# Sums and products with V taken quarter by quarter in the last two attention items of each cross phase

**Trace summary.** One profiled execution on the slowest core, in us unless ns is written; L12 is line 12 of the kernel. 1 busy time (PEld: TensorE's weight loads), 2 busy tenths in 40 slices (PEclk: granted clock), 3 DMA queues, 4 the chain that ended last, 5 costly groups with the idle time before them and its releaser, 6 DMA issues.

```text
span 429.8 us, 15267 instructions; the slowest of 8 cores (423.0 to 429.8 us)
## 1 busy us (share of the span) xinstructions
PE 386.5 (90%) x5954; PEld 317.2 (74%) x5954; DVE 272.7 (63%) x966; ACT 209.4 (49%) x525; POOL 83.7 (19%) x164
## 2 busy tenths in 40 slices
PE   8889999799999999899999999687899986879997
PEld 7657777688766777679999899565667865657686
DVE  6678888647778788852552523678665448875642
ACT  6335555445445555355656566354352542443354
POOL 5322222202212222110000200111220131221210
PEclk9889999979969999989999999999898999997999
DMA  4544445201434556200000100111220022221100
GB/s 102 117 114 94 102 102 140 91 2 24 92 88 117 148 127 175 78 2 2 2 2 7 32 20 21 37 40 40 50 64 3 2 58 57 52 63 40 38 4 24
DMA packets 61634, 25.49 MB, mean 59 GB/s; under 512 B 50555, under 2 KB 57212, under 8 KB 61564
## 3 DMA queue, kind: packets, MB, share of 16 engines
q1 hardware_dynamic: 60732, 24.26, 23.2%
q10 hardware_dynamic: 832, 0.26, 0.3%
HBM read 10.08 MB, written 0.26 MB: 24 GB/s over the span
## 4 chain that ended last, share of the span: by engine, by line
issue 71%; POOL 14%; PE 11%; DVE 2%; ACT 1%; ACTq 0%; POOLq 0%; DVEq 0%
POOL RSTD L496 5%; POOL PARTS L507 4%; POOL XB L502 4%; PE OB L1538 2%; PE T L1524 2%; PE A L1336 1%; PE A L1387 1%; PE MB L1514 1%; POOL GATE L577 1%; PE MB L1336 1%; PE OB L1504 1%; PE A L1363 1%; ACT PT L1202 0%; DVE XN L625 0%; PE A L1392 0%
## 5 line engine op out<-in xcount | busy, mean ns | idle before, releaser
L674 DVE TENSOR_REDUCE NEGM<-S 128x4 f32<-128x308 f32 (+1 forms) x144 | 79.8, 574 | 10.0 <-PE S L1447 6.5
L496 POOL TENSOR_TENSOR RSTD<-VE,NHALF 128x1 f32<-128x1 f32 x55 | 30.2, 549 | 175.6 <-DVE VE L619 175.6
L1147 ACT ACTIVATE PTC<-T 77x512 f32<-77x512 f32 x72 | 40.6, 591 | 47.2 <-PE T L1467 46.2
L1147 ACT ACTIVATE PT<-T 128x512 f32<-128x512 f32 x72 | 40.1, 594 | 38.7 <-PE T L1482 21.2
L681 DVE RECIPROCAL REC<-OB 128x128 f32<-128x128 f32 x36 | 34.4, 956 | 35.9 <-PE OB L1504 35.9
L507 POOL TENSOR_TENSOR PARTS<-QK,PARTS 128x256 bf16<-128x256 f32 x36 | 24.1, 670 | 155.9 <-ACT PARTS L1189 155.9
L1462 PE MATMUL T<-QKS 64*77 64x128 bf16 (+1 forms) x448 | 42.0, 224 | 2.9 <-ACT PTC L1147 2.0
L1202 ACT ACTIVATE PT<-T,COL 128x128 f32<-128x128 f32 x112 | 32.0, 369 | 21.5 <-PE T L1524 21.5
L1467 PE MATMUL T<-MT,PICK 64*77 64x128 bf16 (+1 forms) x448 | 40.2, 219 | 0.0
L1437 PE MATMUL S<-QKS 64*128 64x77 bf16 (+1 forms) x448 | 35.6, 214 | 4.6 <-DVE NEGM L674 3.7
L1538 PE MATMUL OB<-W,PT 128*128 128x128 f32 x264 | 35.7, 278 | 2.4 <-ACT PT L1202 1.7
(11 more groups left out here) (170 smaller groups left out, 723.1 us busy)
## 6 DMA issues: line engine op xcount, KB each, us to landing
QKS<-PARTS SPq DMA_DIRECT2D x212, 64.0 KB, 2.1
W<-weights SPq DMA_DIRECT2D x31, 256.0 KB, 3.6
X<-x SPq DMA_DIRECT2D x1, 320.0 KB, 3.6
ROW<-rows SPq DMA_DIRECT2D x1, 320.0 KB, 3.1
TILE<-tiles SPq DMA_DIRECT2D x1, 320.0 KB, 2.7
QKS<-PARTS ACTq DMA_DIRECT2D x4, 64.0 KB, 2.3
ROW<-rows SPq DMA_DIRECT2D x1, 256.0 KB, 2.8
out<-X SPq DMA_DIRECT2D x4, 64.0 KB, 1.5
```

The lines of the kernel that those rows point to most:

```text
L496: nc.gpsimd.tensor_tensor(RSTD[:, p:p + 1], VE[:, p:p + 1], NHALF[:, :], ALU.pow).then_inc(sem["x_rstd"], 1)
L674: nc.vector.tensor_reduce(NEGM[:, it.n % 2, u % 2, u // 2:HH:2], S_BANK[u % 2][:, 0:4 * it.keys].rearrange("p (h k) -> p h k", h=4), AX.X, ...
L1147: nc.scalar.activation(probs(it)[0:it.keys, 4 * u:4 * u + 4, :].rearrange("p h s -> p (h s)"), T_BANK[u % 2][0:it.keys, :], ACT.Exp, scale ...
```

**Starting point.**

- time, median of 3 runs: 431.8 us (431.35 to 432.14)
- span of the profiled execution, slowest core (6): 429.8 us
- spans of the eight cores: 423.0 to 429.8 us
- mean granted TensorE clock, core 6; highest of all cores: 0.956; 0.980
- busy on core 6: TensorE, VectorE, ScalarE, GpSimd: 386.5, 272.7, 209.4, 83.7 us

**Reference program.**

```python
x = _layernorm(tgt, n2_g, n2_b)
tgt = tgt + _mha_cross(x, memory, ca_in_w, ca_in_b, ca_out_w, ca_out_b)
...
scores = jnp.einsum('bhqd,bhkd->bhqk', q, k) / jnp.sqrt(jnp.float32(Dh))
p = jax.nn.softmax(scores, axis=-1)
out = jnp.einsum('bhqk,bhkd->bhqd', p, v).transpose(0, 2, 1, 3).reshape(B, S, D)
return out @ out_w.T + out_b
```

**Change tried.** In the branch `last_two`, the eight zero matmuls ahead of `turn_x` are gone. The sums of quarter 0 go ahead of the turned scores of quarter 3; after these follow the sums of quarter 1 and the products with V of quarters 0 and 1; then `turn_x(new)`; then sums and products of quarter 2, and of quarter 3; then `project(new)`, which stood between the sums and the products. The ten zero matmuls ahead of `project_out` stay. The products wait for their own quarter's exponentials. All other items keep their order.

```diff
+            def quarter_times_v(it, r):
+
+                if r == 0:
+                    wait(pe, *all_to("v_ready", it.n))
+                    wait(pe, *all_to("mT_ready", it.n + 1))
+                wait(pe, *at("exp_done", it.n, r + 1))
+                for j in range(4):
+                    last = nc.tensor.matmul(M_BANK[4 * DH * j:4 * DH * (j + 1), S:2 * S], V32[:, it.slot, 4 * j + r, :],
+                                            probs(it)[:, 4 * r + j, :], start=r == 0, stop=r == 3, skip_group_check=True)
+                if r == 3:
+                    last.then_inc(sem["pv_done"], 1)
+
             def probs_times_v(it):
-                wait(pe, *all_to("v_ready", it.n))
-                wait(pe, *all_to("mT_ready", it.n + 1))
                 for r in range(4):
-                    for j in range(4):
-                        last = nc.tensor.matmul(...)
-                last.then_inc(sem["pv_done"], 1)
+                    quarter_times_v(it, r)
...
-                    turned_scores(cur, 3)
                     last_two = not (far and far.att)
                     if last_two:
-                        keep_busy(8, S_BANK[0])
+                        sums(cur, 0)
+                        turned_scores(cur, 3)
+                        sums(cur, 1)
+                        quarter_times_v(cur, 0)
+                        quarter_times_v(cur, 1)
+                        turn_x(new)
+                        sums(cur, 2)
+                        quarter_times_v(cur, 2)
+                        sums(cur, 3)
+                        quarter_times_v(cur, 3)
+                        project(new)
+                        if not out_later(cur):
+                            keep_busy(10, S_BANK[0])
+                            project_out(cur)
+                        routes(n)
+                        continue
+                    turned_scores(cur, 3)
...
                     if not out_later(cur):
-                        if last_two:
-                            keep_busy(10, S_BANK[0])
                         project_out(cur)
```

More of the change, by code:

```diff
@@ L1507, in sums @@
                     last.then_inc(sem["sums_done"], 1)
+            def quarter_times_v(it, r):
[8 more added lines that the diff above has]
+                    last.then_inc(sem["pv_done"], 1)
             def probs_times_v(it):
-                wait(pe, *all_to("v_ready", it.n))
-                wait(pe, *all_to("mT_ready", it.n + 1))
                 for r in range(4):
-                    for j in range(4):
-                        last = nc.tensor.matmul(M_BANK[4 * DH * j:4 * DH * (j + 1), S:2 * S], V32[:, it.slot, 4 * j + r, :],
-                                                probs(it)[:, 4 * r + j, :], start=r == 0, stop=r == 3, skip_group_check=True)
-                last.then_inc(sem["pv_done"], 1)
+                    quarter_times_v(it, r)
             def project_out(it):
```

**Predicted.** One chain was taken to bound these items: TensorE up to the last sums, reciprocals, multiply into AT, output projection. Late layers +0.95, items 8 and 9 -1.2, layer 1 -0.2 us: -0.45 us, or 431.3 us, range 429.9 to 432.7.

**Outcome.** Run time went up by 0.75%.

| | before | after |
|---|---|---|
| time, median of 20 runs each | 431.74 us | 435.87 us |
| ratio | 1 | 1.0075, 95% interval 1.0049 to 1.0101 |
| mean span of all cores | 427.2 us | 428.6 us |
| mean span of each run's slowest core | 429.9 us | 432.9 us |
| granted clock of all cores; of the core with the lowest | 0.968; 0.960 | 0.972; 0.958 |

The last five lines of the table are worked out from the spans and clocks that every run lists (15 runs after; before, 20 runs that were made beside the experiments). At an equal mean clock a core is 2.6 to 2.8 us longer, for the 3.2 us which the ratio says.

What follows compares the result with a forecast made beforehand.

Steps and rivals of the forecast that it cites:

- the size of the loss in the late layers: Items 38, 49 and 50 lose about 0.2 us each, item 37 about 0.35, as reciprocals start later: +0.95 us.
- the gain in layer 0: Item 9 does half its sums and products while idle for XN; item 8 passes its sums 0.2 us later: net -1.2 us.
- Layer 1, forecast -0.2 us: The two items of layer 1 lie between the late items and item 9: about -0.2 us together.
- The rival: Costlier matmul changes and clock falling in late layers too, 0.3 us more in six items: 433.1 us; slower by over 0.2%: 0.21.

**Why the time rose where a small gain was forecast.**

The main cause: the change puts three quarters of the products with V ahead of the last sums, and the sums, not the products, are what the reciprocals, the multiply, the output projection and the next item wait for. In the last items of layers 2 and 3 TensorE runs without a gap up to the sums, so each of these four items became 0.52 to 0.55 us longer (6.90 to 7.42 us and 6.14 to 6.69 us from one item's reciprocals to the next's), 2.1 us in all of about 3.2. In layers 0 and 1, which were to win this back, nothing was won: with the new order there alone the kernel took 1.0026 (0.9996 to 1.0055) of the time of before, where 1.4 us less (0.997) had been forecast. With the products moved behind the last sums, all else as changed, the kernel took 0.9983 of the time of before instead of 1.0075. With the new order in layers 2 and 3 alone it took 1.0058. So two steps failed: the size of the loss in the late layers, and the gain in layer 0.

Point by point, against what the prediction had:

- **That the late layers lose on the sums' path: right. The size: wrong, the first step that failed.** It had 0.81 us of products less 0.62 us of zeros, 0.2 us an item. Measured between starts, the products cost 0.77 us, the zeros gave back only 0.46 us (0.62 us is their shown time with the tail that the next matmul overlaps), and the sums and `turn_x` themselves grew by 0.21 us from changing between 32-column and wider matmuls, a term that the sum held at zero. That makes 0.52 us. The forecast of 0.95 us for the four items became 2.1 us.
- **The change between shapes** shows in the rows: a quarter's sums take 0.24 us until the next start where products of the same shape follow, and 0.35 us ahead of the turned scores (64 rows, 77 columns); two quarters of products take 0.55 us ahead of `turn_x`, where two quarters of sums took 0.45 us in one piece (half of the 0.90 us from their first start to that of the products). The Trainium skill (TensorEngine Tiling (Array Packing), Key Properties) says that a change of tiling mode drains TensorE. The trace agrees, with 0.1 us for such a change at full clock. The drain and the first weight load of the other shape were not told apart.
- **That item 9 wins by working while it waits for XN, with -1.2 us net for items 8 and 9: wrong, the second step that failed.** At the same clock (0.89 over 16 us, falling in the same place) what follows item 9 started 10.67 us after item 8's reciprocals instead of 11.26 us, 0.59 us earlier, but item 8 had taken 0.52 us longer and not 0.2: 0.07 us net. At full clock item 9 gave 0.32 us, so that the two items lost 0.2 us. Half of item 9's sums and products did move into its idle time; yet its first sums, now ahead of the turned scores of quarter 3, stood 0.84 us idle. In the program their wait is for item 8's result to be added, a wait that lay hidden behind other work before. What was won in layer 0 was clock, which the sum did not have: over 16 us around items 8 and 9, 5 of 8 cores held 1.00 after the change and none before. A core at 1.00 after took 0.7 us less over the two items than the core at 0.89 before.
- **Layer 1, forecast -0.2 us: 0.1 us where the clock held, and a loss of up to 5 us where it did not.** From item 21's reciprocals to the first of layer 2 it took 116.24 us before and 116.15 us after on cores at 1.00. But 4 of the 8 cores ran items 23 and 24 at 0.79 or less over 16 us, two of them at 0.58 and 0.59, and these two needed 121.1 us. In the four kernels profiled with products ahead of the last sums in layers 0 and 1, 14 of 32 cores were at 0.79 or less there; in the four without, none of 32 was below 0.89. This fits the run with the new order in layers 0 and 1 alone, whose mean core was 0.3 us shorter and whose slowest core was 1.2 us longer than before.
- **The rival, slower by costlier changes of shape and a falling clock, at 433.1 us: both halves happened in part.** The changes of shape cost more, as it said (0.21 us an item). The clock fell where the rival had put it, in the late layers, and in layer 1 besides. In the late layers 11 of 32 steps to items 37, 38, 49 and 50, one execution on eight cores, were over 0.1 us longer than undisturbed ones, against 4 of 32 before; but with all products behind the sums there were 12, and that kernel took no more time than before, so that these falls do not explain the loss. In layer 1 the falls stand only in the kernels with products ahead of the sums, as said above. Over many runs the mean clock did not fall (0.972 after, 0.968 before), since in layer 0 it fell less often. But the time is that of the slowest core, and the core with the lowest clock had 0.958 for 0.960. Twice as many zeros ahead of the projection raised the mean clock to 0.976, but left as many cores at 0.79 or less in layer 1 (4 of 8), and gave a ratio of 1.0051, too near the change's to tell. How much of the 3.2 us is the clock in layer 1 was not measured apart: the late items' 2.1 us leave 1.1 us. Why the clock falls in layer 1 in this order stays open.

**What to carry to other kernels.**

Ahead of moving work forward, ask which of two results the next engine waits for first: work that finished under another engine's 0.96 us costs nothing there and its full time once it stands in front. Take the price of a run of matmuls from start to start of its neighbours, not from its shown time, and add a term for every new change between narrow and wide matmuls. Before a difference between two cores is called a gain of the order, compare their clocks over that very stretch: most of the 0.7 us that one core won in layer 0 was clock. With eight cores and the slowest one as the metric, look at every core's span and clock: a change can shorten the mean core and lengthen the kernel.

**What the runs showed of the hardware.**

- Eight zero matmuls are not free padding, and perhaps not plain waste either. With them taken out of the old order, the undisturbed steps shrank by 0.34 to 0.41 us, and the kernel still took 1.0091 of its time, at a mean granted clock of 0.963 for 0.968 (four runs). With the products behind the sums and no zeros no such fall was seen (0.968; ten runs). The Trainium skill (TensorE: Matmul & The Clock Gate, Part 1: The HAM clock gate) says that the clock gate follows how busy TensorE has recently been, and has two levels, 1.2 and 2.4 GHz. The trace agrees with the levels: the records of every core hold 0.5 and 1.0 and nothing between.
- The same kernel on the same chip has cores that differ by 10 us in one run (423.3 to 433.4 us with the new order in layers 0 and 1 only), and the granted clock goes with it (0.984 to 0.956).
- The order of the same matmuls on TensorE goes with the stage in which the clock falls: with all products behind the last sums the lowest core had a granted clock of 0.89 over 16 us around items 23 and 24, with three quarters of them ahead it had 0.58 (one profiled execution each).
